# Head weights and the first head tile loaded into dead buffers of the stage before, and that stage's tail reordered

### What does this kernel compute?

```python
R = jnp.einsum('bnd,ned->bne', attn_r, int_Wr) - jnp.einsum('bnd,ned->bne', attn_i, int_Wi)
I = jnp.einsum('bnd,ned->bne', attn_r, int_Wi) + jnp.einsum('bnd,ned->bne', attn_i, int_Wr)
...
phase = jnp.arctan2(Ii * Rj - Ri * Ij, Ri * Rj + Ii * Ij)
f = jnp.cos(phase) * strength[..., None]
sup_r = jnp.einsum('bijd,bjd->bd', f, R)
sup_i = jnp.einsum('bijd,bjd->bd', f, I)
norm = jnp.sqrt(jnp.sum(sup_r ** 2 + sup_i ** 2, axis=-1, keepdims=True) + 1e-08)
...
mr = sup_r @ meas_Mr.T - sup_i @ meas_Mi.T
mi = sup_r @ meas_Mi.T + sup_i @ meas_Mr.T
amp = jnp.sqrt(mr ** 2 + mi ** 2)
out = jax.nn.gelu(_ln(amp @ post_W.T + post_b, post_g, post_be), approximate=False)
...
h = jnp.maximum(h @ W_top1 + b_top1, 0.0)
h = jnp.maximum(h @ W_top2 + b_top2, 0.0)
y = h @ W_top3
```

### Which lines change?

The head's weight pieces, the split parts and the first tile of `units` and `zero_masks` get buffers that both stages share. In the mixing they hold the output projection's weights (`head_hi`), its split inputs (`head_lo`), the raw interaction weights (`unit_0`), `w_sum` (`zero_0`) and `o_raw` (`top2_both`). When the last raw interaction weights have been split, tile 0 of `units` and `zero_masks` is loaded; when the output projection of the last step is done, all 18 weight pieces are loaded in five DMAs (1 MB each, 512 KB for `w_top2`). ScalarE makes the 18 high parts during the last step's tiles (4, 4, 6 and 4), VectorE the 8 low parts of the measurement weights there, in place; GpSimd makes the other 10 low parts in the top stage, one behind each of its first 10 additions. The mixing's gathers stand at the start of each step on GpSimd, not one behind each tile, and for the last tiles VectorE combines tile 31 ahead of the reciprocal of tile 30, and GpSimd sums the squares of tile 31 ahead of the unit vector of tile 30. The core of the diff (what only follows from the shared buffers, such as `unit[:, slot]` to `unit[slot][:]`, is left out):

```diff
...
+    HEAD_LOADS = [0, 1, DT, 2, 3]
+    HEAD_HIGHS = [[(0, i) for i in range(DT)], [(1, i) for i in range(DT)],
+                  [(DT, i) for i in range(2)] + [(2, i) for i in range(DT)], [(3, i) for i in range(DT)]]
+    HEAD_LOWS = [[(0, 0), (0, 1), (0, 2)], [(0, 3), (1, 0), (1, 1)], [(1, 2), (1, 3)]]
...
-        wo_hi, wo_lo = sb("wo_hi", [P, 2, DT, D], F32R), sb("wo_lo", [P, 2, DT, D], F32R)
...
+        wo_hi, wo_lo = (head_hi[:, part * PARTS:(part + 1) * PARTS].rearrange("p (a t) n -> p a t n", a=2)
+                        for part in range(2))
...
-        w_raw = sb("mix_w_raw", [P, PARTS, D], F32)
-        w_sum = sb("mix_w_sum", [P, 2, D], F32)
+        w_raw = unit_0[:].rearrange("p n c d -> p (n c) d")
...
-        o_raw = sb("o_raw", [P, O_SLOTS, COLS], F32)
-        ot_hi, ot_lo = sb("ot_hi", [P, 2, DT, COLS], F32R), sb("ot_lo", [P, 2, DT, COLS], F32R)
...
+        ot_hi, ot_lo = (head_lo[:, part * PARTS:(part + 1) * PARTS].rearrange("p (a t) c -> p a t c", a=2)
+                        for part in range(2))
...
+        def head_piece(group, i):
+
+            if group < DT:
+                return tuple(of[:, group * DT + i] for of in (head_hi, head_lo, head_raw))
+            half = slice(i * D, (i + 1) * D)
+            return top2_both[:, 0, half], top2_both[:, 1, half], top2_raw[:, half]
...
+            sp.wait_ge(re_lo_made, N * DT)
+            sp.wait_ge(dif_lo_made, N * DT)
+            sp.wait_ge(sum_lo_made, N * DT)
+            sp.wait_ge(z_stored, 16 * (FIRST_DONE + 1))
+            sp.dma_start(zero_0[:], z_dram[0]).then_inc(first_in, 16)
+            sp.wait_ge(u_stored[FIRST_DONE % 2], 16 * (FIRST_DONE // 2 + 1))
+            sp.dma_start(unit_0[:], u_dram[0]).then_inc(first_in, 16)
+            sp.wait_ge(wo_done, STEPS * PARTS)
+            for group in HEAD_LOADS:
+                if group < DT:
+                    pieces = slice(group * DT, (group + 1) * DT)
+                    sp.dma_start(head_raw[:, pieces], w_head[:, pieces]).then_inc(head_in[group], 16)
+                else:
+                    sp.dma_start(top2_raw[:], w_top2.rearrange("p t n -> p (t n)")).then_inc(head_in[2], 16)
+            sp.wait_ge(first_in, 32)
             for slot in range(2):
                 sp.wait_ge(r_stored[slot], 16 * TILES // 2)
                 sp.wait_ge(u_stored[slot], 16 * TILES // 2)
             sp.wait_ge(z_stored, 16 * TILES)
+            sp.wait_ge(head_in[2], 32)
+            sp.wait_ge(head_in[3], 16)
...
-                else:
+                for f in range(N):
+                    gather(step, f)
+                if step:
                     squares_sum(step * T - 1)
                     unit_vector(step * T - 1)
-                for t in range(T):
-                    if t + 1 < T or step + 1 == STEPS:
-                        squares_sum(step * T + t)
+                for t in range(T - 1):
+                    squares_sum(step * T + t)
+                    if step + 1 < STEPS or t < T - 2:
                         unit_vector(step * T + t)
-                    gather(step, t)
+            squares_sum(TILES - 1)
+            unit_vector(TILES - 2)
+            unit_vector(TILES - 1)
             pool.wait_ge(gathered, 16 * BT * N)
...
+                for group, i in HEAD_HIGHS[t]:
+                    hi, _, raw = head_piece(group, i)
+                    act.wait_ge(*((head_in[2], 32) if t == 2 else (head_in[group], 16)))
+                    nc.scalar.copy(hi, raw).then_inc(head_hi_made, 1)
...
+                    if step + 1 == STEPS and t < 3:
+                        high_of_head(t)
                     k1_to_sbuf(i)
                     store(i)
                     if t + 1 < T or i + 1 == TILES:
                         squares(i)
             root(TILES - 1)
+            high_of_head(3)
             store_unit(TILES - 2)
             store_unit(TILES - 1)
...
+            def low_of_head(t):
+                for group, i in HEAD_LOWS[t]:
+                    hi, lo, raw = head_piece(group, i)
+                    dve.wait_ge(head_hi_made, group * DT + i + 1)
+                    low_part(nc.vector, lo, raw, hi)
...
-                    if step or t:
-                        reciprocal(step * T + t - 1)
-                    combine(step * T + t)
-            reciprocal(TILES - 1)
+                    i = step * T + t
+                    if i + 1 == TILES:
+                        combine(i)
+                        reciprocal(i - 1)
+                        reciprocal(i)
+                    else:
+                        if i:
+                            reciprocal(i - 1)
+                        combine(i)
+                        if step + 1 == STEPS:
+                            low_of_head(t)
...
-        w_hi, w_lo = sb("wh_hi", [P, WP, D], F32R), sb("wh_lo", [P, WP, D], F32R)
...
-        def w_piece(part, i):
-            if i < WP:
-                return (w_hi, w_lo)[part][:, i]
-            return (w2_hi, w2_lo)[part][:].rearrange("p a n -> p (a n)")[:, (i - WP) * D:(i - WP + 1) * D]
-
-        def w_stage(i):
-            return (sup, msq)[i % STAGES // 2][:, i % 2]
+        POST_PIECES, TOP2_PIECES, TOP1_PIECES = DT, DT + 2, 2 * DT + 2
+
+        def late_piece(i):
+
+            if i < POST_PIECES:
+                return w_hi[:, POST + i], w_lo[:, POST + i], head_raw[:, POST + i]
+            if i < TOP2_PIECES:
+                half = slice((i - POST_PIECES) * D, (i - POST_PIECES + 1) * D)
+                return top2_both[:, 0, half], top2_both[:, 1, half], top2_raw[:, half]
+            i += TOP1 - TOP2_PIECES
+            return w_hi[:, i], w_lo[:, i], head_raw[:, i]
...
             sp.dma_start(ident[:], ident_dram).then_inc(ident_in, 16)
-            for i in range(PIECES):
-                if i >= STAGES:
-                    sp.wait_ge(w_lo_made, i - STAGES + 1)
-                src = w_head[:, i] if i < WP else w_top2[:, 2 * (i - WP):2 * (i - WP) + 2].rearrange("p a n -> p (a n)")
-                sp.dma_start(w_stage(i), src).then_inc(w_in[i % STAGES], 16)
-                if i == STAGES - 1:
-                    load_r(0, 0)
-                    load_u(1, 1)
+            load_u(1, 1)
+            load_r(0, 0)
             load_r(1, 1)
...
+            def low_of_head(i):
+                hi, lo, raw = late_piece(i)
+                low_part(nc.gpsimd, lo, raw, hi).then_inc(head_lo_made, 1)
+
...
                         add_zeros(s, slot, p)
+                        if isinstance(s, int) and s < 2 and s * NP + p < TOP1_PIECES:
+                            low_of_head(s * NP + p)
...
-                    high_of_w(range(PIECES))
                 if t2:
...
-            def low_of_w(pieces):
-                for i in pieces:
-                    dve.wait_ge(w_hi_made, i + 1)
-                    low_part(nc.vector, w_piece(1, i), w_stage(i), w_piece(0, i)).then_inc(w_lo_made, 1)
-
             def cosine(i, slot, p):
                 if p == 0:
...
             def sum_two(i, slot):
-                if isinstance(i, int) and i == 0:
...
                     masks(s, slot, 2)
-                if isinstance(s, int) and s == 0:
-                    low_of_w(range(PIECES // 2))
...
-                pe.wait_ge(w_lo_made, PIECES)
                 pe.wait_ge(st_lo_made, 3 * i + 3)
...
+                pe.wait_ge(head_lo_made, TOP1_PIECES)
...
+                pe.wait_ge(head_lo_made, TOP2_PIECES)
...
-          nc.sbuf_tensor("strength", [P, BT, N * N], F32) as strength):
...
+          nc.sbuf_tensor("unit_0", [P, N, 2, D], F32) as unit_0,
+          nc.sbuf_tensor("zero_0", [P, N, D], BF16) as zero_0,
+          nc.sbuf_tensor("head_hi", [P, 4 * DT, D], F32R) as head_hi,
+          nc.sbuf_tensor("head_lo", [P, 4 * DT, D], F32R) as head_lo,
+          nc.sbuf_tensor("top2_both", [P, 2, DT * D // 2], F32R) as top2_both):
+        top2_raw = nc.alloc_sbuf_tensor_at("top2_raw", [P, DT * D // 2], F32, offset=nc.sbuf_base - DT * D * 2)
+        head_raw = nc.alloc_sbuf_tensor_at("head_raw", [P, 4 * DT, D], F32, offset=nc.sbuf_base - 5 * DT * D * 4)
```

More of the change, by code:

```diff
@@ L937, in _, with mixing_stage @@
                 attend(LAST, h)
-def mixing_stage(nc, o_dram, w_o, b_o, w_int, r_dram, u_dram, z_dram, ids, tables, idx, strength):
+def mixing_stage(nc, o_dram, w_o, b_o, w_int, r_dram, u_dram, z_dram, ids, tables, idx, strength,
+                 w_head, w_top2, head_hi, head_lo, head_raw, top2_both, top2_raw, unit_0, zero_0):
     T = 4
@@ L946, in mixing_stage @@
     TILES = STEPS * T
+    FIRST_DONE = (N - 1) * HALF * T
     O_SLOTS = 4
+    HEAD_LOADS = [0, 1, DT, 2, 3]
+    HEAD_HIGHS = [[(0, i) for i in range(DT)], [(1, i) for i in range(DT)],
+                  [(DT, i) for i in range(2)] + [(2, i) for i in range(DT)], [(3, i) for i in range(DT)]]
+    HEAD_LOWS = [[(0, 0), (0, 1), (0, 2)], [(0, 3), (1, 0), (1, 1)], [(1, 2), (1, 3)]]
+    HEAD_BYTES, TOP2_BYTES = 4 * DT * D * 4, DT * D * 4
+    shared_end = nc.sbuf_base
     WO_BANKS, K_BANKS = 3, 5
```

(99 more changed lines are left out.)

### What does the profiler show before the change?

One profiled execution on the slowest core, in us unless ns is written; L12 is line 12 of the kernel. 1 busy time (PEld: TensorE's weight loads), 2 busy tenths in 40 slices (PEclk: granted clock), 3 DMA queues, 4 the chain that ended last, 5 costly groups with the idle time before them and its releaser, 6 DMA issues. The chain is left out here.

```text
span 3147.3 us, 44803 instructions
## 1 busy us (share of the span) xinstructions
PE 2974.6 (95%) x14416; PEld 2457.2 (78%) x14416; DVE 1458.3 (46%) x1726; ACT 1449.6 (46%) x2261; POOL 1282.5 (41%) x1010
## 2 busy tenths in 40 slices
PE   8999999999999999999799999999979999945997
PEld 6888888888888888888688888888857778733776
DVE  1004433102002443300476666666647777748994
ACT  3223645423223554622556566566544554422443
POOL 4444544444444444444323244223154554533220
PEclk9999999999999999999999999999989999978999
DMA  4332333533323233333422233222134334235430
GB/s 154 97 110 94 94 113 117 174 120 117 97 96 108 94 100 114 127 120 120 135 67 67 66 84 77 58 69 73 27 125 152 130 109 159 95 153 195 173 130 7
DMA packets 236336, 339.83 MB, mean 108 GB/s; under 512 B 20433, under 2 KB 127313, under 8 KB 233041
## 3 DMA queue, kind: packets, MB, share of 16 engines
q1 hardware_dynamic: 210448, 281.76, 28.8%
q10 hardware_dynamic: 24768, 56.73, 4.7%
q0 software_dynamic: 1024, 0.07, 0.1%
HBM read 265.08 MB, written 73.40 MB: 108 GB/s over the span
## 5 line engine op out<-in xcount | busy, mean ns | idle before, releaser
L45 POOL TENSOR_TENSOR w_lo<-w_raw,w_hi 128x512 fp32r<-128x512 f32 x548 | 714.6, 1307 | 791.9 <-ACT w_hi L181 791.7
L181 ACT CAST w_hi<-w_raw 128x512 fp32r<-128x512 f32 x548 | 339.3, 623 | 847.3 <-PE enc_mm L40 831.3
L38 PE MATMUL enc_mm<-x_hi,w_hi 128*128 128x512 f32 x1664 | 650.0, 391 | 13.0 <-DVE x_lo L45 12.3
L39 PE MATMUL enc_mm<-x_lo,w_hi 128*128 128x512 f32 x1664 | 648.1, 389 | 0.0
L40 PE MATMUL enc_mm<-x_hi,w_lo 128*128 128x512 f32 x1664 | 647.9, 389 | 0.0
L38 PEld LDWEIGHTS enc_mm<-x_hi,w_hi 128*128 128x128 f32 x1664 | 312.7, 188 | 79.4 <-DVE x_lo L45 12.3
L39 PEld LDWEIGHTS enc_mm<-x_lo,w_hi 128*128 128x128 f32 x1664 | 312.8, 188 | 66.0 <-issue 1.0
L40 PEld LDWEIGHTS enc_mm<-x_hi,w_lo 128*128 128x128 f32 x1664 | 312.8, 188 | 64.9
L45 POOL TENSOR_TENSOR s_lo<-s_raw,s_hi 128x512 fp32r<-128x512 f32 x128 | 161.8, 1296 | 487.5 <-ACT s_hi L533 487.5
L38 PE MATMUL proj_ps<-s_hi,wq_hi 128*128 128x512 f32 x512 | 207.7, 406 | 13.5 <-POOL s_lo L45 12.1
L40 PE MATMUL proj_ps<-s_hi,wq_lo 128*128 128x512 f32 x512 | 201.1, 393 | 0.0
(11 more groups left out here) (214 smaller groups left out, 6174.8 us busy)
## 6 DMA issues: line engine op xcount, KB each, us to landing
w_raw<-w_enc SPq DMA_DIRECT2D x548, 256.0 KB, 2.6
s_raw<-s_both SPq DMA_DIRECT2D x128, 256.0 KB, 3.8
s_both<-s_out ACTq DMA_DIRECT2D x64, 256.0 KB, 2.2
attended<-o_sb SPq DMA_DIRECT2D x128, 128.0 KB, 2.6
o_raw<-attended SPq DMA_DIRECT2D x64, 256.0 KB, 4.0
mixed<-ri_out ACTq DMA_DIRECT2D x32, 512.0 KB, 2.6
units<-mix_unit ACTq DMA_DIRECT2D x32, 512.0 KB, 5.4
unit<-units SPq DMA_DIRECT2D x8, 2048.0 KB, 9.1
```

The lines of the kernel that those rows point to most:

```text
L38: nc.tensor.matmul(out, w_hi, x_hi, start=start, stop=False, **more)
L39: nc.tensor.matmul(out, w_hi, x_lo, start=False, stop=False, **more)
L45: return engine.tensor_tensor(lo, full, hi.bitcast(F32), ALU.subtract)
L181: nc.scalar.copy(w_hi[:, ch], w_raw[:, ch]).then_inc(w_hi_made, 1)
```

### How fast was the old version?

| | |
|---|---|
| time before, median of 3 runs | 3148.94 us (3145.63 to 3149.27) |
| the profiled execution's own time | 3149.16 us |
| its span in the profile | 3147.3 us |
| PE (TensorE) busy | 2974.6 us, 95% |
| DVE (VectorE) busy | 1458.3 us, 46% |
| ACT (ScalarE) busy | 1449.6 us, 46% |
| POOL (GpSimd) busy | 1282.5 us, 41% |
| last matmul of the mixing | 2792.1 us after the span's start |
| first DMA issue of the top stage | 2816.1 us |
| PE bounds the top stage from | about 2911 us |

### What happened to the run time?

Faster: a run takes 0.81% less time than it did.

The changed kernel takes 3122.78 us, median of 4 runs (3120.83 to 3124.35), against 3147.98 us before in the same comparison (3145.63 to 3149.27): ratio 0.9919, 95% interval 0.9907 to 0.9931, so 25.2 us faster. The forecast was 3121 us, 3114 to 3131.

The account below looks back on a forecast made before the run. The prediction took TensorE to bound the kernel except in a seam of about 118 us between mixing and top stage, set by latency and VectorE. There 5.5 + 26 - 3 = 28 us go: 3149 - 28 = 3121 us, range 3114 to 3131.

Parts of the forecast that it names:

- one joint sum for both: Top stage: 26 us gained in one term, with the 9.64 us first load and the staging-slot waits not priced apart.
- Start of the top stage: From the first tile's load to the end of the first weighted state: 23 us in place of 49.
- GpSimd would slow VectorE: Top stage: GpSimd's twelve instructions of some 1.65 us slow VectorE when both run; allowed for in the 23 us.
- Step 1: Top stage, step 1: the other four pieces cost about 3 us.
- Tail of the mixing: Last matmul to the top stage's first load, 24 us before: reordered combination, sum of squares and gathers take 5.5 us off.
- TensorE's own work stays the same: Whole kernel: the change acts only in the seam of about 118 us, set by latency and VectorE.
- this way to a loss: Last mixing step: late head loads hold up TensorE's banks some 12 us, GpSimd stretches steps 0, 1: 3155 us; slower 0.02.
- The sum: Whole kernel: 5.5 + 26 - 3 = 28 us gained, all ahead of where TensorE binds again; 3121 us.

### Why was the prediction right?

**The main cause.** The kernel became faster because the top stage no longer waits for its own inputs when it begins: the first weighted state of tile 0 comes 23.0 us after the stage's first DMA issue where it came 47.8 us after it. These 24.8 us compare with 25.2 us between the two profiled spans; in the other stretches 10.7 us gained and 10.2 us lost nearly cancel. Two waits went away together. One is the load of the first tile, 9.64 us on the chain. The other is the ring of four staging slots, through which 18 weight pieces had to pass while tile 0 was computed. With the tail reordered and the first tile early, but the weights still staged, the kernel took 3134.3 us, and loads of weights held 19.2 us of the chain; taking the weights out of the ring brought it to 3122.8 us, 11.5 us in the medians. By the traces that made the start of the stage 19.7 us shorter (42.8 to 23.0) and cost 4.0 us in step 1, 4.3 us in the mixing's last step and 2.4 us in its tail.

**It was mostly the waits, and partly the arithmetic.** VectorE is busy for 30.1 of the 47.8 us before and for 22.7 of 23.0 us after, so 17.5 of the 24.8 us were idle time and 7.3 us its work. The eight subtractions of 0.69 us that moved into the mixing account for 5.5 us of that work (an estimate from their durations). The ten that moved to GpSimd account for little: put back on VectorE in step 0, with their data already there, they left the kernel at 3122.7 us, the changed kernel's time.

**The two waits overlapped, so neither has a price of its own.** The early first tile was worth 5.1 us while the weights were staged (3139.3 to 3134.3 us) and 10.0 us once they were not (3132.8 to 3122.8 us); the traces show the same, 4.6 and 9.1 us in the time to the first weighted state. The weights out of the ring were worth 6.5 us with the first tile late (3139.3 to 3132.8) and 11.5 us with it early, with an error of a microsecond or more, since these medians come from different comparisons. Together they gave 16.6 us. The forecast had one joint sum for both and needed no split.

**Start of the top stage, forecast at 23 us to the end of the first weighted state in place of 49: right.** It took 24.3 us. That GpSimd would slow VectorE in it was right as well: with its ten subtractions left out (and the high part of the weights read in place of the low one) the first weighted state came 5.3 us earlier, step 1 took 26.1 us in place of 30.1, and the kernel 3116.0 us, 6.8 us less. Step 1 cost 4.0 us more than before where 3 were forecast. In the trace a VectorE product of 1.23 us takes 2.2 us beside a running GpSimd instruction. The Trainium skill, page "GPSIMD Engine Reference", section "1. Specifications", says that GpSimd's SBUF interfaces are shared with VectorE and contend with VectorE instructions that have two SBUF inputs; these products have two, and the trace agrees, with 1.23 and 2.2 us.

**Tail of the mixing, forecast at 5.5 us less: right in the number, with two effects in it where the forecast had one.** From the last matmul to the first issue of the top stage it went from 24.0 to 18.4 us. The new order of instructions alone gives more: with nothing else changed it took 16.0 us there, and the kernel 3139.3 us, 7.6 us less than before. In the changed kernel 2.4 of these 8.0 us are lost again on ScalarE, which there copies the head's weights too: its last evacuation starts 2.7 us after the last matmul, where with the reorder alone it starts 0.4 us after it. With the head's loads issued in four portions instead of at once it starts 1.9 us after it and the time is 17.6 us; no run left the copies out. That 5.5 us came so close to 5.6 is luck. What the order of the gathers and that of VectorE's and GpSimd's last instructions are each worth was not tried apart.

**What the forecast left out, first: the early steps of the mixing got 5.1 us shorter.** It said that TensorE's own work stays the same, and held the moved gathers to matter in the tail alone. From the first product of the mixing to the first of step 6 it takes 353.4 us with the reordered tail alone and 353.6 in the changed kernel, against 358.7 before. It is not that TensorE waits less: in this stretch its waits come to 17.0 us before, 16.3 with the reorder alone and 17.9 in the changed kernel. The matmuls follow each other faster, in two ways. One is the granted clock, which fell less often in these traces. In the products of the mixing's first step, 144 matmuls without a wait, it was 0.95 before and 1.00 with the reorder, and they took 35.2 and 33.7 us. Over the stretch 36 matmuls start over 0.3 us behind the one ahead with no wait between, 11 with the reorder alone and 22 in the changed kernel; that is 5.8, 1.1 and 3.1 us more than at the usual 0.233 us. Five more kernels with the same reorder have 14 to 32 such starts, so this part varies from kernel to kernel and may be chance. The other shows only where the output projection's weights and inputs lie in the shared buffers: its matmuls then start 0.227 us apart in place of 0.233, which is 3.4 us over the stretch, while those of the other products stay at 0.233. So the 5.1 us are 2.7 of clock and 3.4 of spacing, less 1.0 more of waits. What makes the clock fall less often, and why the shared buffers bring the projection's matmuls closer together, was not tried.

**What it left out, second: the last step got 4.4 us longer.** It named this way to a loss, late head loads that hold up ScalarE and then TensorE's banks, but gave it no term in the sum. It happened in part, and by another path: it was not the head loads that were late but a store beside them. The 4.5 MB queued at once keep the DMA engines 100% busy from 2755 to 2765 us; ScalarE waits 8.2 us for the store of a unit vector whose buffer it needs, the evacuations behind it come late, TensorE stands still for 2.58 us, and its granted clock is 0.83 in the ten microseconds in which it stood and restarted, where it had been 1.00. TensorE's rows give the whole price: 3.0 us between two starts that are 0.23 us apart elsewhere, and then eight starts about 0.43 us apart, together the 4.4 us. With the loads issued in four portions, the last three each behind a finished store, the stop is gone, the time from the first product of step 6 to the mixing's last matmul is 90.7 us in place of 95.6, and the kernel 3116.6 us. The Trainium skill, page "DMA: Bandwidth & Descriptors", section "Issuing engines are not separate DMA queues", says that transfers issued by different engines run on the same 16 DMA engines and interleave; the trace agrees, since ScalarE's store took 11.5 us beside loads issued by SyncE.

**The sum.** Its terms add up to 28.5 us, which it rounds to 28. By the spans 5.1 us gained and 4.4 us lost were missing from it, step 1 and the start of the stage came 2.3 us above their terms, the rest of the top stage is 1.2 us longer and the time up to the mixing's first product 0.5 us. That leaves 25.2 us. The start of the stage, which makes up nearly all of the gain, was foreseen by its mechanism; that the two missing terms cancel within 0.7 us was luck. Part of the 1.2 us lies in the drain: in the last 49 us the granted clock was 0.93 before and 0.86 after. It was 0.86 with the reordered tail alone as well, and 0.93 in the changed kernel with its low parts on VectorE. Why was not settled.

### What carries over to other kernels?

When one stage's buffers are dead before its end, load the next stage's first inputs and weights into them, and count the two waits as one: the value of removing either depends on whether the other is still there. A bulk load moved under a busy stage is not free because the DMA engines are idle on average; issue it in portions, behind the small stores whose buffers the stage is waiting for, or the gain is partly paid back as a stop of the engine that bounds the kernel. At the end of a stage, order each engine's last instructions by what the end waits for: here that alone, with the gathers moved out of the way, took 8.0 us off the time from the last matmul to the next stage's first DMA issue.

### What did the runs show of the hardware that was not expected?

- A TensorE stop of 2.58 us in an otherwise full stretch came with a granted clock of 0.83 in the ten microseconds around it; the mixing's last step got 4.4 us longer, so the stop cost more than its own length: the eight starts behind it are about 0.43 us apart in place of 0.23. In the same ten microseconds without the stop the granted clock was 1.00.
- Loads queued by one engine delayed another engine's 512 KB store far beyond its usual time: it was issued at 2759.76 us and ScalarE, which waited 8.2 us for it, went on at 2771.30, so it took 11.5 us while up to 4.5 MB were in flight, where such stores have a median of 2.7 us from issue to landing in the kernel before, from 2740 to 2880 us.
- A load of 256 KB behind others took 9.87 us, and 2.7 us a few microseconds later with little in front.
- The output projection's matmuls start 0.227 us apart in the kernels that keep its operands in the shared buffers and 0.233 us apart in those that do not; the other products of the mixing start 0.233 us apart in both. The cause is open.
